# Slot attention and a mixture of experts on one core: the end of the attention stage in new written orders, and the next group's context steps one expert earlier

## The chip, the core and the metric

The kernel runs on one core of a Trainium2 chip. Its engines run side by side, each through a list of its own, and wait for each other by semaphores: TensorE (PE, matrix products; the loading of its weights is listed apart as PEld), VectorE (DVE), ScalarE (ACT), GpSimd (POOL) and SyncE (SP), which issues the transfers here. The metric is the device time of one launch in microseconds (us), the median of several runs.

## What is computed

`x` has 32 batches of 56 rows of 128; `ctx_1024` has 32 batches of 1500 rows of 128. First comes slot attention with a GRU (three iterations), then a mixture of eight experts of which each row takes two. Cut to what matters:

```
Pn = rmsnorm(P, input_norm_w); k_proj = Pn @ Wk.T; v_proj = Pn @ Wv.T
for _ in range(3):
    q_proj = rmsnorm(slots, slot_norm_w) @ Wq.T
    attn = softmax(einsum('bkd,bmd->bkm', q_proj, k_proj) * SCALE, axis=-2)
    attn = attn / (sum(attn, axis=-1, keepdims=True) + EPS)
    slots = gru_cell(einsum('bkm,bmd->bkd', attn, v_proj), slots, ...)
x = x + slots                       # P = ctx_1024, slots start as layernorm(x)
y = layernorm(x)
probs = softmax(y @ router_w.T); the two largest of eight are kept
out = x + sum over the experts e of w[e] * (gelu(y @ w1[e].T) @ w2[e].T)
```

## The kernel before

The 32 batches go through in four groups of eight (`NPAIR`, `body(i, more)`; `more` is true but for the last group). Every engine has its list written out by hand, in loops over numbered rounds; no scheduler reorders anything. A number in fp32 is carried as a high and a low half in fp16 (`HI`, `LO`), and a product takes three matmuls (`PRODUCTS`).

**Attention stage.** A group makes 24 steps: three iterations over eight batches. Step `s` is: 36 matmuls of scores on PE (`scores`), the maximum over the slots on DVE (L1032), its subtraction (L1057), the exponential on ACT (L733), the sum on DVE (L1039), scaled (L1061) and inverted (L1075), the division on POOL (L854), the high half on ACT (L719), the low half on POOL (L848), and on PE 36 and 24 matmuls into `upd_ps` (`update`, L462 and L467), the sums and their weights. The update of step `s` stands three rounds behind its scores. PE makes scores 4 after update 0. Two steps are one GRU group (`gs`, 12 per stage): DVE divides the update (L1078, L1081), PE makes the gates (`gates_of_slots` L480 from the old slots, `gates_of_updates` L488 from the update) into one bank, `gru_ps[:, 0]`, ACT takes tanh (L708, L713, L729), DVE makes `npre` (L1046, L1050) and the new slots `h` (L1065, L1071).

**From the last step to the first gelu.** The last four groups, 8 to 11, are at once the four tiles of 112 rows of the FFN. Each is turned by PE (`turn_slots`, L394), added to x with its statistics on DVE (`add_slots`, L916 to L921), has its reciprocal root on POOL (`rstd_tile`, L802, L803), is normalized on DVE (`norm_tile`, L925) and turned back (`turn_ffn_input`, L400). When all four are there, ACT copies them as `ycols` and its high half (L627, L740), DVE makes the low half (L1092), PE the router's logits (L581). DVE takes the router's maximum (L997), ACT an exponential (L742), and then ACT loads the table with gelu (L743).

**FFN.** 32 chunks, four for each expert `e`. Chunk `n` is `up` on PE (3 matmuls, L496), gelu on ACT (L751), the high half on ACT (`hid_hi`, L747, one chunk behind), the low half on DVE (`hid_lo`, L1100), and `down` on PE (12 matmuls, L509). At each expert's end DVE adds the weighted sum (L1113). `up` of chunk `n` waits for the low half of chunk `n - 3`.

**The next group's context** is prepared beside this. For each batch `b`: square on ACT (`square_ctx`, L613), sum on DVE (`sum_squares`, L883), reciprocal root and multiplication on POOL (`scale_ctx`, L788, L789, L791), high half on ACT (`rows_hi`, L618), low half on DVE (`rows_lo`, L887), and a transposing transfer. The raw rows lie in three buffers, `b % 3`, and a buffer is loaded again when `rows_lo` has split what was in it:

```
                if b >= RAW:
                    wait(sp, rows_ready, nth(j, PAIR, b - RAW + 1))
...
                sp.dma_start(ctx_raw[0:XDMA_ROWS, r], src[0:XDMA_ROWS]).then_inc(ctx_loaded[r], DMA)
```

At chunk `n`, counted as expert `e` and `c = n % 4`, the queries of the next group have fixed places too (`QUERIES_AT`, `TURN_Q_AT`, chunks 21 and 27); POOL has their reciprocal root (`first_rstd_h`, L812) between the scaling of batch 6 and that of batch 7.

## Time and profile before

| | us |
|---|---|
| median of three runs | 780.38 (779.99 to 782.31) |
| the profiled execution | 780.16 |
| its span, from the first instruction to the last | 777.6 |
| DVE busy in the span | 660.0 (85%) |
| PE busy in the span | 615.5 (79%) |
| POOL busy in the span | 512.2 (66%) |
| ACT busy in the span | 495.0 (64%) |

The profile takes one execution. Its own time is 2.6 us over its span, for what lies around the first and last instruction. A busy share is a mean over the stages: a group of eight takes some 180 us, of which 86 are attention steps, 26 the stretch to the first gelu and 68 to 69 the FFN; the last group's FFN takes 46.

### The profile page before, as it was taken

To read this page: it belongs to the slowest core of one execution; us is meant where nothing else is said; L and a number is where in the kernel's file an instruction comes from. 1 tells how busy PE (TensorE), PEld (TensorE's weight loads), DVE (VectorE), ACT (ScalarE), POOL (GpSimd) and SP (SyncE) were. 2 spreads that over 40 slices of the span, in tenths; PEclk is the share of its full clock that TensorE was granted. 3 is DMA by queue.
4 is the path that set the end of the run, shared out by engine and by line. 5 is a ranking of instruction groups with operands and counts; after the bars stand their busy time and mean duration, and the time that the engine had idled before them with its cause. 6 is when DMAs were issued, how large, how long until landed. Compare 5 with 4: busy or idle time off the path is not lost.

```text
span 777.6 us, 28408 instructions
## 1 busy us (share of the span) xinstructions
PE 615.5 (79%) x12300; PEld 531.2 (68%) x12300; DVE 660.0 (85%) x1370; ACT 495.0 (64%) x964; POOL 512.2 (66%) x434
## 2 busy tenths in 40 slices
PE   2566699986868699995777789996677779998697
PEld 1455699974545699984455689996355579997475
DVE  4777799995999889996899789998699779998565
ACT  3666366764877457764878456765786637765475
POOL 5984478887566278888467278888495458888000
PEclk9876899996898799998978889999798879999799
DMA  9673300000876900000487630000197600000000
GB/s 190 145 193 97 82 3 4 5 3 13 161 162 121 209 8 5 3 4 13 98 183 149 145 84 4 4 5 2 42 212 161 116 22 4 4 4 4 1 1 13
DMA packets 89927, 52.04 MB, mean 67 GB/s; under 512 B 75907, under 2 KB 84755, under 8 KB 89803
## 3 DMA queue, kind: packets, MB, share of 16 engines
q1 hardware_dynamic: 89803, 50.23, 30.1%
q8 instruction: 97, 1.59, 0.8%
q14 instruction: 27, 0.22, 0.1%
HBM read 30.29 MB, written 0.92 MB: 40 GB/s over the span
## 4 chain that ended last, share of the span: by engine, by line
DVE 48%; PE 20%; issue 14%; ACT 8%; POOL 6%; DMA 3%; SPq 1%; POOLq 0%; DVEq 0%; ACTq 0%
DVE score_ps L1039 8%; PE score_ps L509 6%; DVE inv_sum L1078 5%; DVE ctx_rows L887 5%; DVE soft L1057 5%; DVE top L1032 5%; DVE hidden L1100 3%; DVE ssq L883 3%; DVE rden L1075 2%; PE upd_ps L496 2%; POOL ctx_raw L791 2%; PE score_ps L496 2%; PE upd_ps L462 2%; DVE upd L1081 2%; DVE npre L1046 2%
## 5 line engine op out<-in xcount | busy, mean ns | idle before, releaser
L854 POOL TENSOR_TENSOR soft<-soft,rden 125x672 f32<-125x672 f32 x96 | 126.1, 1314 | 59.4 <-DVE rden L1075 59.2
L848 POOL TENSOR_TENSOR attn<-soft,attn 125x672 f16<-125x672 f32 x96 | 140.6, 1465 | 35.9 <-ACT attn L719 35.5
L509 PEld LDWEIGHTS score_ps<-w_t,hidden 128*128 128x128 f16 x1536 | 102.2, 105 | 88.7 <-DVE hidden L1100 74.2
L509 PE MATMUL score_ps<-w_t,hidden 128*128 128x128 f16 x1536 | 117.7, 232 | 51.7 <-DVE hidden L1100 51.1
L449 PE MATMUL score_ps<-qk,ctx_cols 128*128 128x56 f16 x3456 | 112.3, 192 | 8.8 <-DVE rden L1075 6.4
L462 PE MATMUL upd_ps<-attn,ctx_rows 126*128 126x56 f16 x3456 | 108.3, 189 | 11.8 <-POOL attn L848 11.5
L462 PEld LDWEIGHTS upd_ps<-attn,ctx_rows 126*128 126x128 f16 x3456 | 105.5, 97 | 14.3 <-POOL attn L848 13.9
L449 PEld LDWEIGHTS score_ps<-qk,ctx_cols 128*128 128x128 f16 x3456 | 103.9, 99 | 9.7 <-issue 9.0
L791 POOL TENSOR_TENSOR ctx_raw<-ctx_raw,ctx_rstd 125x1536 f32<-125x1536 f32 x32 | 101.2, 3163 | 2.5
L719 ACT CAST attn<-soft 125x672 f16<-125x672 f32 x96 | 71.6, 746 | 43.5 <-POOL soft L854 43.5
L733 ACT ACTIVATE soft<-soft 125x672 f32<-125x672 f32 x96 | 73.2, 762 | 40.0 <-DVE soft L1057 39.5
L1032 DVE TENSOR_REDUCE top<-score_ps 125x12 f32<-125x672 f32 x96 | 79.1, 824 | 14.7 <-PE score_ps L449 14.7
L887 DVE TENSOR_TENSOR ctx_rows<-ctx_raw,ctx_rows 125x1536 f16<-125x1536 f32 x32 | 81.9, 2560 | 8.9 <-ACT ctx_rows L618 8.8
L1039 DVE TENSOR_REDUCE score_ps<-soft 125x12 f32<-125x672 f32 x96 | 81.5, 849 | 0.7
L1057 DVE TENSOR_TENSOR soft<-score_ps,top 125x672 f32<-125x672 f32 x96 | 81.5, 848 | 0.3 <-issue 0.2
L467 PE MATMUL upd_ps<-attn,ones 126*128 126x56 f16 x2304 | 77.1, 189 | 0.0
L789 POOL TENSOR_TENSOR ctx_rstd<-ctx_ms,mhalf 125x12 f32<-125x12 f32 x32 | 72.9, 2277 | 2.5
L467 PEld LDWEIGHTS upd_ps<-attn,ones 126*128 126x128 f16 x2304 | 68.2, 97 | 0.0
L708 ACT ACTIVATE gates<-gru_ps,half_rz 128x112 f32<-128x112 f32 x96 | 28.8, 351 | 54.2 <-PE gru_ps L488 54.2
L613 ACT ACTIVATE ctx_cols<-ctx_raw 125x1536 f32<-125x1536 f32 x32 | 47.6, 1487 | 20.1 <-DMA ctx_raw<-in_ctx_dram 20.1
L488 PE MATMUL gru_ps<-upd,wx_t 128*128 128x112 f32 x288 | 44.2, 290 | 18.8 <-DVE upd L1081 18.8
L883 DVE TENSOR_REDUCE ssq<-ctx_cols 125x12 f32<-125x1536 f32 x32 | 55.7, 1741 | 3.0 <-ACT ctx_cols L613 2.9
(144 smaller groups left out, 1186.0 us busy)
## 6 DMA issues: line engine op xcount, KB each, us to landing
ctx_raw<-in_ctx_dram SPq DMA_DIRECT2D x32, 672.0 KB
soft<-in_L_ffn_w_dram SPq DMA_DIRECT2D x16, 256.0 KB, 4.9
ctx_raw<-in_ctx_dram SPq DMA_DIRECT2D x32, 78.0 KB
x_in<-in_x_dram SPq DMA_DIRECT2D x4, 224.0 KB, 2.6
out_dram<-acc SPq DMA_DIRECT2D x4, 224.0 KB, 2.9
ctx_cols<-ctx_rows SPq DMA_TRANSPOSE x24, 7.4
soft<-in_L_xattn_gru_wih_dram SPq DMA_DIRECT2D x1, 192.0 KB, 3.8
soft<-in_L_xattn_gru_whh_dram SPq DMA_DIRECT2D x1, 192.0 KB, 4.4
```

The source lines that it names most:

```text
L449: mm = pe.matmul(score_ps[:, 2 * (s % 2) + c // HALF, o:o + SLOTS], ctx_cols[:, b, cp, c, :], qk[:, g, qp, (b % GROUP) * SLOTS:(b % GROUP ...
L462: pe.matmul(upd_ps[:, gs % 2, o:o + SLOTS], ctx_rows[0:TPE, b, cp, c, :], attn[0:TPE, s % 3, ap, c, :], start=(c == 0 and n == 0), stop=(c ...
L467: mm = pe.matmul(upd_ps[:, gs % 2, GW + o:GW + o + SLOTS], ones16[0:TPE, :], attn[0:TPE, s % 3, ap, c, :], start=(c == 0 and ap == HI), st ...
L509: mm = pe.matmul(score_ps[:, 2 + e % 2, t * D:(t + 1) * D], hidden[:, n % HRING, hp, t * ROWS:t * ROWS + D], w2_t[:, wp, e, c * D:(c + 1) ...
L791: nc.gpsimd.tensor_tensor(rows, rows, ctx_rstd[0:TP, r].unsqueeze(2).to_broadcast([TP, CHUNKS, D]), ALU.mult).then_inc(ctx_scaled, 1)
L848: nc.gpsimd.tensor_tensor(attn[0:TP, s % 3, LO], soft[0:TP, s % 4], attn[0:TP, s % 3, HI], ALU.subtract).then_inc(attn_ready, 1)
L854: nc.gpsimd.tensor_tensor(a, a, rden[0:TP, s % 2].unsqueeze(2).to_broadcast([TP, CHUNKS, SLOTS]), ALU.mult).then_inc(soft_ready, 1)
L883: nc.vector.tensor_reduce(ssq[0:TP, b % 2], squares(b), AX_X, ALU.add).then_inc(ssq_ready, 1)
L887: nc.vector.tensor_tensor(ctx_rows[0:TP, b, LO], ctx_raw[0:TP, b % RAW], ctx_rows[0:TP, b, HI], ALU.subtract).then_inc(rows_ready, 1)
L1032: nc.vector.tensor_reduce(top[0:TP, n % 2], banks, AX_X, ALU.max).then_inc(max_ready, 1)
L1039: nc.vector.tensor_reduce(den_ps, soft[0:TP, s % 4], AX_X, ALU.add).then_inc(den_ready, 1)
L1057: nc.vector.tensor_tensor(soft[0:TP, n % 4].rearrange("p (h c) k -> p h c k", h=2), banks, tops, ALU.subtract).then_inc(shift_ready, 1)
```

## The change

**Attention steps.** `update` becomes `update_hi` and `update_lo`. The first makes the 24 products with the high half of the weights and 12 of their sums, and waits for the high half alone (`attn_hi_ready`); the second makes the other 24 and waits for the low half (`attn_ready`). In the loops they stand one behind the other.

**The end of the stage.** The round loop stops one step earlier, and what follows is written out. The gates of the last GRU group have a bank of their own, `score_ps[:, 0]`, and semaphores of their own; `z_gate` and `zh` have two buffers. The division of steps 22 and 23 is on DVE (`divide_by_sums`) and not on POOL. The last two GRU groups stand interleaved. The copies of the layernorm's output are made in two pieces, three tiles and the last one; the low half is taken from PSUM and not from `ycols`. Of the next group's context, ACT squares batches 0 to 2 here (it was 0 and 1), DVE sums 0 and 1 (1 now behind the low halves, ahead of the router), and POOL's `scale_ctx` of batch 0 is cut in two: its root (`root_ctx`) ahead of the last groups, its multiplication (`multiply_ctx`) behind the last `rstd_tile`.

**FFN.** `rows_hi` of batch 0 comes at chunk 1 (was 2), `rows_hi` of `e + 1` where that of `e` was; `rows_lo` of batch 0 at chunk 2 (was 3), that of `e + 1` where that of `e` was; `square_ctx` of `e + 3` where that of `e + 2` was; `sum_squares` of `e + 2` at `c == 1` where that of `e + 1` was at `c == 0`. POOL's `rstd_rows` comes behind the scaling of batch 3 (was 2). The loads on SP stay as they are.

```
-                wait(pe, attn_ready, nth(i, STEPS, s + 1))
+                wait(pe, attn_hi_ready, nth(i, STEPS, s + 1))
...
+            def update_lo(i, s):
+                b, gs = s % PAIR, s // GROUP
+                wait(pe, attn_ready, nth(i, STEPS, s + 1))
...
+                update_hi(i, STEPS - 4)
+                update_lo(i, STEPS - 4)
+                gates_of_slots(i, LAST)
+                gates_of_slots(i, LAST - 1)
+                update_hi(i, STEPS - 3)
+                update_lo(i, STEPS - 3)
+                update_hi(i, STEPS - 2)
+                update_hi(i, STEPS - 1)
+                update_lo(i, STEPS - 2)
+                turn_slots(i, 1)
+                update_lo(i, STEPS - 1)
+                gates_of_updates(i, LAST - 1)
+                gates_of_updates(i, LAST)
+                turn_ffn_input(i, 0)
+                turn_slots(i, 2)
+                turn_slots(i, 3)
+                turn_ffn_input(i, 1)
+                turn_ffn_input(i, 2)
+                turn_ffn_input(i, 3)
...
+                gate_tanh(i, LAST - 2)
+                gate_of_state(i, LAST - 2)
+                attn_hi(i, STEPS - 3)
+                exponentials(i, STEPS - 1)
+                halve_ghn(i, LAST)
+                candidate(i, LAST - 2)
+                halve_ghn(i, LAST - 1)
+                if more:
+                    square_ctx(i + 1, 0)
+                attn_hi(i, STEPS - 2)
+                attn_hi(i, STEPS - 1)
+                if more:
+                    square_ctx(i + 1, 1)
+                gate_tanh(i, LAST - 1)
+                gate_of_state(i, LAST - 1)
+                candidate(i, LAST - 1)
+                gate_tanh(i, LAST)
+                gate_of_state(i, LAST)
+                candidate(i, LAST)
+                if more:
+                    square_ctx(i + 1, EARLY)
...
-                        if c == 3 and EARLY <= e + 2 < PAIR:
-                            square_ctx(i + 1, e + 2)
-                        if c == 2:
-                            rows_hi(i + 1, e)
+                        if n == 1:
+                            rows_hi(i + 1, 0)
+                        if c == 2 and e + 1 < PAIR:
+                            rows_hi(i + 1, e + 1)
+                        if c == 3 and e + EARLY + 1 < PAIR:
+                            square_ctx(i + 1, e + EARLY + 1)
...
+            def divide_by_sums(i, s):
+                wait(dve, rden_ready, nth(i, STEPS, s + 1))
+                a = soft[0:TP, s % 4]
+                nc.vector.tensor_tensor(a, a, rden[0:TP, s % 2].unsqueeze(2).to_broadcast([TP, CHUNKS, SLOTS]),
+                                        ALU.mult).then_inc(soft_ready, 1)
...
+                maxima(i, STEPS - 1)
+                slot_sums(i, STEPS - 2)
+                subtract_maxima(i, STEPS - 1)
+                lower_sums(i, STEPS - 2)
+                invert_sums(i, STEPS - 2)
+                before_candidate(i, LAST - 2)
+                slot_sums(i, STEPS - 1)
+                divide_by_sums(i, STEPS - 2)
+                lower_sums(i, STEPS - 1)
+                invert_sums(i, STEPS - 1)
+                divide_by_sums(i, STEPS - 1)
+                scale_candidate(i, LAST - 2)
+                new_slots(i, LAST - 2)
+                divide_update(i, LAST - 1)
+                add_slots(i, 0)
+                if more:
+                    sum_squares(i + 1, 0)
+                divide_update(i, LAST)
+                before_candidate(i, LAST - 1)
+                add_slots(i, 1)
+                before_candidate(i, LAST)
+                scale_candidate(i, LAST - 1)
+                new_slots(i, LAST - 1)
+                norm_tile(i, 0)
+                scale_candidate(i, LAST)
+                new_slots(i, LAST)
+                add_slots(i, 2)
+                add_slots(i, 3)
+                for t in range(1, RT):
+                    norm_tile(i, t)
...
-                        if EARLY <= e + 1 < PAIR and c == 0:
-                            sum_squares(i + 1, e + 1)
-                        if e < PAIR and c == 3:
-                            rows_lo(i + 1, e)
+                        if n == 2:
+                            rows_lo(i + 1, 0)
+                        if e + EARLY < PAIR and c == 1:
+                            sum_squares(i + 1, e + EARLY)
+                        if e + 1 < PAIR and c == 3:
+                            rows_lo(i + 1, e + 1)
```

What this does to the lists is shown at three places, by the rows of the built programs (line, operation, output<-inputs, size, and the semaphores waited for).

PE at the first update of a group, before: scores of step 3, the update of step 0, scores of step 4.

```order
L449 MATMUL score_ps<-qk,ctx_cols 128x56 x35
L462 MATMUL upd_ps<-attn,ctx_rows 128x56 [waits attn_ready]
L462 MATMUL upd_ps<-attn,ctx_rows 128x56 x35
L467 MATMUL upd_ps<-attn,ones 128x56 x24
L449 MATMUL score_ps<-qk,ctx_cols 128x56 [waits cols_by_act,rden_ready,cols_by_dve,qk_ready]
```

The same place in the changed kernel:

```order
L456 MATMUL score_ps<-qk,ctx_cols 128x56 x35
L470 MATMUL upd_ps<-attn,ctx_rows 128x56 [waits attn_hi_ready]
L470 MATMUL upd_ps<-attn,ctx_rows 128x56 x23
L474 MATMUL upd_ps<-attn,ones 128x56 x12
L482 MATMUL upd_ps<-attn,ctx_rows 128x56 [waits attn_ready]
L482 MATMUL upd_ps<-attn,ctx_rows 128x56 x11
L485 MATMUL upd_ps<-attn,ones 128x56 x12
L456 MATMUL score_ps<-qk,ctx_cols 128x56 [waits cols_by_act,rden_ready,cols_by_dve,qk_ready]
```

The 60 matmuls are the same in number and size; the wait for the low half has moved from the first of them to the 37th.

POOL at the end of the attention stage, before: the last tile's rstd (`row_var`, `row_rstd`), then the context batch 1 (root and multiplication) and the start of batch 2.

```order
L802 TENSOR_TENSOR row_var<-mv,var_eps 112x1 [waits var_ready]
L803 TENSOR_TENSOR row_rstd<-row_var,mhalf 112x1 [waits pool_order]
L788 TENSOR_TENSOR ctx_ms<-ssq,ssq_eps 125x12 [waits ssq_ready]
L789 TENSOR_TENSOR ctx_rstd<-ctx_ms,mhalf 125x12 [waits pool_order]
L791 TENSOR_TENSOR ctx_raw<-ctx_raw,ctx_rstd 125x1536 [waits pool_order]
```

The same place in the changed kernel:

```order
L892 TENSOR_TENSOR row_var<-mv,var_eps 112x1 [waits var_ready]
L893 TENSOR_TENSOR row_rstd<-row_var,mhalf 112x1 [waits pool_order]
L877 TENSOR_TENSOR ctx_raw<-ctx_raw,ctx_rstd 125x1536
L872 TENSOR_TENSOR ctx_ms<-ssq,ssq_eps 125x12 [waits ssq_ready]
L873 TENSOR_TENSOR ctx_rstd<-ctx_ms,mhalf 125x12 [waits pool_order]
L877 TENSOR_TENSOR ctx_raw<-ctx_raw,ctx_rstd 125x1536 [waits pool_order]
```

The multiplication of batch 0, which stood ahead of the last two tiles, now stands right behind the last tile's rstd and waits for nothing.

ACT from the first gelu on, before: gelu 0 and 1, `hid_hi` 0, gelu 2, and so on; L618 is `rows_hi` of batch 0, L613 is `square_ctx` of batch 2.

```order
L751 ACTIVATE score_ps<-score_ps 128x448 [waits up_ready] x2
L747 CAST hidden<-score_ps 128x448 [waits gelu_ready]
L751 ACTIVATE upd_ps<-upd_ps 128x448 [waits up_ready]
L747 CAST hidden<-score_ps 128x448 [waits gelu_ready]
L618 CAST ctx_rows<-ctx_raw 125x1536 [waits ctx_scaled]
L751 ACTIVATE upd_ps<-upd_ps 128x448 [waits up_ready]
L747 CAST hidden<-upd_ps 128x448 [waits gelu_ready]
L613 ACTIVATE ctx_cols<-ctx_raw 125x1536 [waits ctx_loaded2]
L751 ACTIVATE score_ps<-score_ps 128x448 [waits up_ready]
```

The same place in the changed kernel, where L653 is `square_ctx` of batch 3:

```order
L833 ACTIVATE score_ps<-score_ps 128x448 [waits up_ready] x2
L829 CAST hidden<-score_ps 128x448 [waits gelu_ready]
L658 CAST ctx_rows<-ctx_raw 125x1536 [waits ctx_scaled]
L833 ACTIVATE upd_ps<-upd_ps 128x448 [waits up_ready]
L829 CAST hidden<-score_ps 128x448 [waits gelu_ready]
L658 CAST ctx_rows<-ctx_raw 125x1536 [waits ctx_scaled]
L833 ACTIVATE upd_ps<-upd_ps 128x448 [waits up_ready]
L829 CAST hidden<-upd_ps 128x448 [waits gelu_ready]
L653 ACTIVATE ctx_cols<-ctx_raw 125x1536 [waits ctx_loaded0]
L833 ACTIVATE score_ps<-score_ps 128x448 [waits up_ready]
```

Two `rows_hi` stand ahead of gelu 3 where one stood, and the square ahead of gelu 4 is that of batch 3, which waits for the second load of buffer 0 (`ctx_loaded0`) and not for the first load of buffer 2.

## Rows read from the trace of the kernel before

**Rows 1.** The chain that ended last, middle of the second attention stage (start, us, what).

```profile
284.34 0.87 DVE inv_sum L1078
...
291.86 0.87 DVE inv_sum L1078
```

**Rows 2.** Instructions in order of time, start of the third attention stage [idle before <-releaser].

```profile
448.36 0.75 ACT L719 CAST attn<-soft 125x672 f16<-125x672 f32 x1 [0.98 <-POOL soft L854]
...
449.18 1.46 POOL L848 TENSOR_TENSOR attn<-soft,attn 125x672 f16<-125x672 f32 x1 [0.86 <-ACT attn L719]
...
450.70 1.86 PE L462 MATMUL upd_ps<-attn,ctx_rows 126*128 126x56 f16 x36 [2.17 <-POOL attn L848]
...
452.38 1.30 PE L467 MATMUL upd_ps<-attn,ones 126*128 126x56 f16 x24
...
455.03 0.86 DVE L1032 TENSOR_REDUCE top<-score_ps 125x12 f32<-125x672 f32 x1 [2.94 <-PE score_ps L449]
```

**Rows 3.** Instructions in order of time, end of the second attention stage.

```profile
359.03 0.86 DVE L1078 RECIPROCAL inv_sum<-upd_ps 128x112 f32<-128x112 f32 x1 [1.56 <-PE upd_ps L467]
...
360.37 1.75 DVE L883 TENSOR_REDUCE ssq<-ctx_cols 125x12 f32<-125x1536 f32 x1
...
364.08 0.27 DVE L1071 TENSOR_TENSOR h<-zh,upd_ps 128x112 f32<-128x112 f32 x1
...
364.90 0.29 DVE L916 TENSOR_TENSOR acc<-gru_ps,x_in 112x128 f32<-112x128 f32 x1 [0.55 <-PE gru_ps L394]
...
365.82 0.20 POOL L802 TENSOR_TENSOR row_var<-mv,var_eps 112x1 f32<-112x1 f32 x1 [1.45 <-DVE mv L921]
...
366.68 0.35 DVE L925 TENSOR_SCALAR normed<-acc,mv,row_rstd 112x128 f32<-112x128 f32 x1 [0.71 <-POOL row_rstd L803]
...
369.85 0.19 DVE L997 TENSOR_REDUCE rs_m<-gru_ps 112x4 f32<-112x32 f32 x1 [0.66 <-PE gru_ps L581]
```

**Rows 4.** Second FFN: length; busy PE, PEld, DVE, ACT, POOL; clock, DMA share, GB/s.

```profile
371.80:440.80 69.00, 51.70 (x506) 37.29 (x505) 60.23 (x102) 52.95 (x88) 39.56 (x22) 0.87 0.70 139
```

**Rows 5.** ACT and DVE in order of time, second FFN.

```profile
377.65 0.57 ACT L751 ACTIVATE score_ps<-score_ps 128x448 f32<-128x448 f32 x1
...
377.86 1.76 DVE L887 TENSOR_TENSOR ctx_rows<-ctx_raw,ctx_rows 125x1536 f16<-125x1536 f32 x1
...
385.25 1.48 ACT L613 ACTIVATE ctx_cols<-ctx_raw 125x1536 f32<-125x1536 f32 x1 [2.51 <-DMA ctx_raw<-in_ctx_dram]
386.64 0.53 ACT L751 ACTIVATE score_ps<-score_ps 128x448 f32<-128x448 f32 x1
...
435.39 0.56 ACT L751 ACTIVATE upd_ps<-upd_ps 128x448 f32<-128x448 f32 x1
```

**Rows 6.** POOL and DVE in order of time, a low half and a normalization.

```profile
352.04 1.46 POOL L848 TENSOR_TENSOR attn<-soft,attn 125x672 f16<-125x672 f32 x1
...
352.68 0.90 DVE L925 TENSOR_SCALAR normed<-acc,mv,row_rstd 112x128 f32<-112x128 f32 x1
```

**Rows 7.** POOL and DVE in order of time, second FFN.

```profile
401.07 3.35 DVE L887 TENSOR_TENSOR ctx_rows<-ctx_raw,ctx_rows 125x1536 f16<-125x1536 f32 x1
...
410.35 2.75 POOL L791 TENSOR_TENSOR ctx_raw<-ctx_raw,ctx_rstd 125x1536 f32<-125x1536 f32 x1
...
410.45 4.26 DVE L887 TENSOR_TENSOR ctx_rows<-ctx_raw,ctx_rows 125x1536 f16<-125x1536 f32 x1
...
420.20 3.79 DVE L887 TENSOR_TENSOR ctx_rows<-ctx_raw,ctx_rows 125x1536 f16<-125x1536 f32 x1
```

**Rows 8.** POOL and DVE in order of time, late in the second FFN.

```profile
422.34 2.52 POOL L812 TENSOR_TENSOR first_rstd<-first_ms,mhalf 112x4 f32<-112x4 f32 x1
...
439.25 0.61 DVE L1100 TENSOR_TENSOR hidden<-upd_ps,hidden 128x448 f16<-128x448 f32 x1
```

**Rows 9.** ACT in order of time, the last two gelus of the fourth FFN.

```profile
768.77 0.53 ACT L751 ACTIVATE upd_ps<-upd_ps 128x448 f32<-128x448 f32 x1 [0.26 <-PE upd_ps L496]
770.00 0.53 ACT L751 ACTIVATE upd_ps<-upd_ps 128x448 f32<-128x448 f32 x1 [0.26 <-PE upd_ps L496]
```

345 lines of the change are left out of this document (203 added, 142 removed).

## The prediction, made before the changed kernel ran

> **What bounds the kernel now.** I read the busy times of the stretches first, then the chain that ended last, then the engines in order of time around the three places that the change touches. Times below are of the second group of eight batches (attention from 259.9, FFN to 440.8) unless said otherwise; the first group and the third repeat it, and the fourth has no next group behind it.
>
> In the middle of the attention stage the chain stays on VectorE (DVE): the same reciprocal comes back every 7.52 us, and two steps of DVE work fill that time [rows 1]. What other engines do there is hidden. The places where DVE itself waits are the ends of the stage. At its start, DVE waits 2.94 us for the scores of step 4, which stand on TensorE (PE) behind the first update, which waits for the low half of the attention weights from GpSimd (POOL) [rows 2]. At its end a serial chain runs through the last two GRU groups (upd, gates, tanh, candidate, h), each group behind the other, and then through the last layernorm tile to the router and the first gelu [rows 3]. In the FFN, DVE is busy 60.23 of 69.00 us, ScalarE (ACT) 52.95, PE 51.70 [rows 4]: no one is full, and the steps that prepare the next group's context (square, sum, scale, hi, lo, reload) lie on the same engines in a fixed order with the 32 chunks.
>
> **Edit 1: the update is split in a high and a low half, in all 24 steps.** The 60 matmuls of a step remain. 36 of them now wait for the high half only, which ACT finishes at 448.36 + 0.75 = 449.11, while POOL finishes the low half at 450.64 [rows 2]. PE is idle for those microseconds. The first 36 cost at the pace of the rows (36 at 1.86 us, 24 at 1.30) about 1.24 + 0.65 = 1.9 us, so they end at about 451.0, after the low half has come; the rest follows without a gap. The scores of step 4, and DVE's wait, end 450.70 - 449.15 = 1.55 us earlier. POOL's chain behind it does not move for two steps, but it is as long as a DVE step there. I take 1.5 us for each of four groups: **-6.0 us** (bounds 0, if POOL sets the next steps, and -6.2). In the middle of the stage the split is worth nothing, since DVE is the cover; if DVE were not full, it would be a gain and no loss.
>
> **Edit 2: the stretch to the first gelu.** I walked it with the durations of the rows, from DVE's 345.48, up to which the order is the old one.
> - The last two divisions move from POOL to DVE. The trace has no such division on DVE; over the same 672 elements its nearest row is 0.86 (the maximum) [rows 2], and a tensor-tensor with both inputs in SBUF takes 1.76 for 1536 elements [rows 5], so 0.8 to 0.9; I take 0.85. DVE subtracts step 23's maxima to 347.9, ACT has its exponentials at 348.9 (behind a cast), DVE sums them to 349.8 and divides step 22 to 350.6 and step 23 to 351.9. ACT has the square of context batch 0 ahead of the last two casts (to 351.5), so these end at 352.85, POOL's two low halves (1.46 each [rows 2]) at 355.1, and PE's last 24 matmuls at 356.2, against 359.03 when its reciprocal starts now [rows 3].
> - The last group's gates have a bank of their own, so its chain is only upd, gates, tanh, npre, candidate, h. From 356.2: reciprocal and product to 357.4, PE to 358.4, tanh behind group 10's candidate to 359.25, npre to 359.85, candidate to 360.25; DVE has group 10's h and one normalization ahead of the last h. I get it at 361.2, against 364.08 + 0.27 now [rows 3]: 3.2 us earlier.
> - Behind it stands more than before: the statistics of tile 2 (0.85 of the 0.92 us from L916 at 364.90 to POOL's 365.82 [rows 3]), then those of tile 3 with its rstd (1.78, to L925 at 366.68). From the turned h at 361.5 that makes 364.1.
> - POOL's next instruction is now the multiplication of context batch 0, with no wait of its own. It is a big instruction on SBUF, and such a one stops DVE: normalizing a tile took 0.90 us beside a POOL instruction that ended at 353.50, 0.08 us before it, against 0.35 alone [rows 3, 6]; and 4.26 us went to a DVE step of 1.76 that began 0.10 us after this very multiplication [rows 5, 7]. So the normalization of tile 3 ends at 364.1 + 2.75 + 0.1 = 366.9, and with turn (0.5), two copies (0.45) and the low split (0.3) the split of y is done at 368.15.
> - Then DVE sums the squares of batch 1 (1.75 [rows 3]) before it looks at the router: 369.85, which is exactly when it does now [rows 3]. From there exp, table load and gelu are as before. So the first three groups gain **0** here (bounds -2.0, if tile 3 isn't stopped: then the split of y comes 2.0 earlier; and +0.5).
> - In the fourth group there is neither multiplication nor sum: 3.2 less one tile's statistics, **-2.4 us**.
>
> The Trainium skill, "SBUF — State Buffer", section "SBUF: two separate sides", speaks against this order: it says that DVE and GpSimd share one port pair as an exclusive lock, which goes to whichever starts first for its whole instruction. The trace agrees in both rows named (0.08 us after the other's end). By that rule the term is 0; without it, it would be -6.0 for three groups.
>
> **Edit 3: the context steps in the FFN come one expert earlier.** The square of batch 3 is now ACT's last item before gelu 4; it was the last before gelu 8 (the rows of the order in the section on the change). It needs batch 3 in buffer 0, which is loaded only after DVE has split batch 0 (rows_lo). That order has moved by one chunk only: from DVE's chunk 3 to chunk 2. From the start of that split to the square it takes 385.25 - 377.86 = 7.4 us now [rows 5].
> - New: hid_lo 0 at 373.3; the small router steps behind it are held to about 375.2 by the multiplication of batch 1 (the sum at 369.85, a root of about 2.5 as in [rows 8], 2.75), and end at 375.9; the sum of batch 2 to 377.6; hid_lo 1 and six router steps to 379.4; rows_lo 0 from 379.4. The square of batch 3 starts at 379.4 + 7.4 = 386.8, and gelu 4 at about 388.1. Now gelu 4 starts at 377.65 and gelu 8, behind that square, at 386.64 [rows 5].
> - So ACT waits from 377.7 to 386.8, some 9 us, PE and DVE run dry behind it, and the kernel stands where it stood, 1.5 us later and with four chunks fewer done. **+1.5.**
> - The pattern of four chunks with one batch goes on as before (gelu 8 to gelu 31: 48.8 us [rows 5]). Three of eight rows_lo lose the port to POOL now (3.35, 4.26 and 3.79 [rows 7]: 6.1 us over 1.76 in all). The sum stands one chunk nearer to rows_lo (0.55), so that DVE would come first more often; part of these waits is hidden by PE and ACT. I take **-2.0** of -6.1.
> - The scaling of batch 7 on POOL now queues behind first_rstd, which is bound to chunk 22: 2.52 us [rows 8], and ACT needs it at chunk 26, not 30: **+2.7** (bounds 0 and +4).
> - Four chunks without context work remain at the end. Such chunks take 770.00 - 768.77 = 1.24 us in the fourth group [rows 9]: **+5.0** (to 10 at a low clock of PE).
> - hid_lo 31, at 439.25 now [rows 8], no longer stands behind a rows_lo; I take 1.0 of that step's 1.76 [rows 5], since ACT's table load hides the rest: **-1.0.**
>
> Sum of an FFN: +6.2 us, and **+18.6** for three (bounds of one: about -0.6 with all port waits gone and none new, +9.5). The fourth has no context steps.
>
> **Sum.** -6.0 + 0 - 2.4 + 18.6 = +10.2 us on the profiled execution's 780.16 us (span 777.6), which lies 0.2 us under the median of 780.38: **790.5 us**.
>
> **Rivals.**
> - *DVE keeps the port and the FFN wins it back* (faster). If rows_lo comes first each time, all 6.1 us go, and the scaling of batch 7 is in time: an FFN is 1.5 - 6.1 + 5.0 - 1.0 = -0.6, the sum -10.2, 770 us. It decides from an FFN below +2.0 on. For it: DVE is the busiest engine there. Against it: ACT's idle microseconds come back only if ACT and PE aren't the next limit, and both are busy three quarters of the FFN [rows 4].
> - *Tile 3 isn't stopped*: -6.0 more, 784.5 us. For it: DVE's instruction is small and the two are released within 0.1 us; against it [rows 6, 7].
> - *The split update brings nothing*, as POOL sets steps 4 and 5: 796.5 us.
> - *The FFN's stall costs more*: PE cold after 4 us without work, and the normalization of the next x blocked in turn: FFN +9.5, 800 us.
>
> **How the numbers follow.** Forecast 0.58 (its own range 785 to 797), tile 3 free 0.13, FFN won back 0.12, split worth nothing 0.08, stall dearer 0.09. A measurement here tells 0.3%, 2.3 us, from no change. Faster by that: the second case and a thin tail, 0.13; within: 0.07; slower: 0.80. The range leaves out the far half of the cases at both ends: 776 to 801.
>
> **What the profile will show.** Right: ACT's square of a batch in the first chunks idles some 9 us before it, by the DMA; gelu 4 comes some 16 us after the start of the FFN; DVE's wait for the scores of step 4 is about 1.4 us; the normalization of three tiles is some 3 us long in three groups and short in the fourth; the last four chunks run at 1.24 us. Wrong: if rows_lo and multiplications no longer meet and the chunks between go at under 1.9 us each, the FFN isn't longer and the forecast falls.

## The result and the profile after

The changed kernel takes **792.41 us** (median of 4 runs, 791.11 to 793.60), the kernel before 781.35 us (median of 4, 779.99 to 784.81): a ratio of **1.015**, 95% interval 1.0115 to 1.0185. It is slower by 11.1 us where 10.2 were forecast (790.5 us, range 776 to 801).

Where the time went is best read from two marks that both kernels have in every group: DVE's first maximum of the attention stage, and the end of ACT's table load, at which the first gelu starts. The four attention stages run from the first mark to the second, the FFNs from the second to the next first. All are from one profiled execution each (spans 777.6 and 791.2 us).

| us | before | after | difference | forecast |
|---|---|---|---|---|
| prologue, to the first maximum | 80.79 | 82.67 | +1.9 | 0 |
| attention stages 1 to 3 | 110.50, 110.18, 110.50 | 108.33, 107.64, 109.31 | -2.2, -2.5, -1.2 | -1.5 each |
| attention stage 4 | 109.64 | 104.35 | -5.3 | -3.9 |
| FFNs 1 to 3 | 70.35, 70.56, 69.36 | 78.05, 77.66, 77.42 | +7.7, +7.1, +8.1 | +6.2 each |
| FFN 4 | 45.72 | 45.77 | 0 | 0 |

The prologue's code is untouched; in the traces of the other kernels with three context buffers it runs from 81.78 to 83.31 us, so that the 80.79 of before is a short one, and some 2 us of the difference of the two spans (13.6) are no effect of the change. Sizes below therefore lean on the timed ratios, and on a profile where a stage shows the same thing three times.

**Attention.** The wait of [rows 2] is nearly gone. In order of time, start of the third attention stage of the changed kernel:

```profile
461.14 1.46 POOL L932 TENSOR_TENSOR attn<-soft,attn 125x672 f16<-125x672 f32 x1 [0.86 <-ACT attn L761]
...
462.66 0.48 PE L482 MATMUL upd_ps<-attn,ctx_rows 126*128 126x56 f16 x12 [0.44 <-POOL attn L932]
...
464.42 0.86 DVE L1136 TENSOR_REDUCE top<-score_ps 125x12 f32<-125x672 f32 x1 [0.38 <-PE score_ps L456]
```

PE still waits for POOL's low half, but 0.44 us and not 2.17, since 36 of the 60 matmuls are done by then. DVE's wait for the scores of step 4 is 0.38 us here. This stage still gains least, and the trace shows where: a few rows on, PE stops for 2.19 us, released by nothing that the profile shows (`issue`).

```profile
466.98 0.59 PE L500 MATMUL gru_ps<-h,wh_t 128*128 128x112 f32 x3 [2.19 <-issue]
```

As it begins, between 464.4 and 465.8, the queue that brings instructions moves one packet of 0.02 MB. The trace of every kernel with edit 1 has such a stop early in the third attention stage (0.8 to 2.8 us), several have one in the second too; the two kernels without edit 1 (before and ffn_alone below) have none there. That PE waited for its own code is likely, and not shown.

The end of the second stage answers to [rows 3]:

```profile
355.41 0.85 DVE L1162 TENSOR_TENSOR soft<-soft,rden 125x672 f32<-125x672 f32 x1
...
366.20 0.27 DVE L1189 TENSOR_TENSOR h<-zh,upd_ps 128x112 f32<-128x112 f32 x1
...
369.06 2.75 POOL L877 TENSOR_TENSOR ctx_raw<-ctx_raw,ctx_rstd 125x1536 f32<-125x1536 f32 x1
369.12 2.77 DVE L1027 TENSOR_SCALAR normed<-acc,mv,row_rstd 112x128 f32<-112x128 f32 x1 [0.43 <-POOL row_rstd L893]
...
373.06 1.74 DVE L985 TENSOR_REDUCE ssq<-ctx_cols 125x12 f32<-125x1536 f32 x1
374.72 0.18 DVE L1099 TENSOR_REDUCE rs_m<-gru_ps 112x4 f32<-112x32 f32 x1
```

The division on DVE costs the 0.85 us that were taken for it. The normalization of tile 3 is released 0.06 us behind the start of POOL's multiplication and ends with it, 2.77 us for 0.35; then comes the sum, then the router. From the last h to the router's maximum it is 8.5 us here and 5.8 in [rows 3]. In the fourth group, without multiplication and sum:

```profile
738.23 0.27 DVE L1189 TENSOR_TENSOR h<-zh,upd_ps 128x112 f32<-128x112 f32 x1
...
741.15 0.35 DVE L1027 TENSOR_SCALAR normed<-acc,mv,row_rstd 112x128 f32<-112x128 f32 x1 [0.43 <-POOL row_rstd L893]
...
743.46 0.19 DVE L1099 TENSOR_REDUCE rs_m<-gru_ps 112x4 f32<-112x32 f32 x1 [0.69 <-PE gru_ps L621]
```

**FFN.** ACT, DVE and SP in order of time, second FFN of the changed kernel; these answer to [rows 5] and [rows 8]:

```profile
376.70 0.96 ACT L833 ACTIVATE score_ps<-score_ps 128x448 f32<-128x448 f32 x2
...
384.57 1.76 DVE L989 TENSOR_TENSOR ctx_rows<-ctx_raw,ctx_rows 125x1536 f16<-125x1536 f32 x1
...
386.36 0.33 SPq L301 DMA_DIRECT2D ctx_raw<-in_ctx_dram  x1
...
392.22 1.48 ACT L653 ACTIVATE ctx_cols<-ctx_raw 125x1536 f32<-125x1536 f32 x1 [9.54 <-DMA ctx_raw<-in_ctx_dram]
...
393.61 0.53 ACT L833 ACTIVATE score_ps<-score_ps 128x448 f32<-128x448 f32 x1
...
439.74 1.47 ACT L658 CAST ctx_rows<-ctx_raw 125x1536 f16<-125x1536 f32 x1 [2.50 <-POOL ctx_raw L877]
...
442.12 0.56 ACT L833 ACTIVATE upd_ps<-upd_ps 128x448 f32<-128x448 f32 x1
```

Gelu 4 (393.61) starts 16.9 us after gelu 0. The chain behind the wait reads in four rows: DVE splits batch 0 at 384.57, SP reloads its buffer at 386.36, ACT's square gets the data at 392.22, and the gelu stands behind the square. The same FFN by windows (length, then busy us of PE, PEld, DVE, ACT, POOL, the granted clock, DMA share, GB/s), to be held beside [rows 4]:

```profile
376.70:454.35 77.65, 52.11 (x533) 36.88 (x530) 63.03 (x106) 51.88 (x86) 40.87 (x23) 0.84 0.65 132
376.70:393.60 16.90, 6.86 (x50) 3.63 (x47) 12.34 (x19) 7.36 (x10) 9.42 (x5) 0.70 0.42 82
393.60:442.10 48.50, 34.57 (x347) 24.94 (x347) 42.79 (x70) 37.31 (x64) 31.45 (x18) 0.88 0.80 165
442.10:448.90 6.80, 6.60 (x56) 4.86 (x57) 3.50 (x5) 4.44 (x11) 0.00 (x0) 0.75 0.37 70
```

The busy times of PE, ACT and POOL moved by 0.4 to 1.3 us and DVE's by 2.8; the added time is idle time, most of it in the first 16.9 us (ACT 7.36 and PE 6.86 us busy). Over the whole program ACT's squares wait 38.9 us for the reload (20.1 before), its hi casts 14.5 us for POOL (3.8 before); DVE's low halves fall from 2560 to 2105 ns in the mean, DVE's wait for scores from 14.7 to 4.1 us.

### The profile page after: what moved, and what is told of

It is laid out like the page before. It is cut to its first block, busy times and chain, and to the rows that moved or that the text cites. A ratio compares the mean times of both kernels' runs of the same rounds, so it can differ in the third digit from the quotient of the medians.

```text
span 791.2 us, 28468 instructions
## 1 busy us (share of the span) xinstructions
PE 615.8 (78%) x12300; PEld 528.4 (67%) x12300; DVE 671.0 (85%) x1382; ACT 495.9 (63%) x972; POOL 495.3 (63%) x426
## 4 chain that ended last, share of the span: by engine, by line
DVE 43%; PE 17%; issue 14%; POOL 10%; ACT 10%; DMA 6%; SPq 1%; DVEq 0%; POOLq 0%; ACTq 0%
DVE score_ps L1147 7%; PE score_ps L532 5%; DVE soft L1142 4%; DVE top L1136 4%; DVE inv_sum L1194 4%; DMA ctx_raw<-in_ctx_dram 4%; DVE ssq L985 3%; DVE ctx_rows L989 3%; POOL ctx_raw L877 3%; DVE rden L1157 2%; POOL attn L932 2%; PE upd_ps L519 2%; POOL ctx_rstd L873 2%; POOL soft L948 2%; PE score_ps L519 2%
## 5 line engine op out<-in xcount | busy, mean ns | idle before, releaser
L948 POOL TENSOR_TENSOR soft<-soft,rden 125x672 f32<-125x672 f32 x88 | 115.4, 1312 | 74.6 <-DVE rden L1157 74.6
L456 PE MATMUL score_ps<-qk,ctx_cols 128*128 128x56 f16 x3456 | 105.6, 187 | 11.2 <-DVE rden L1157 6.8
L456 PEld LDWEIGHTS score_ps<-qk,ctx_cols 128*128 128x128 f16 x3456 | 97.0, 96 | 12.5 <-issue 10.4
L761 ACT CAST attn<-soft 125x672 f16<-125x672 f32 x96 | 71.2, 745 | 44.4 <-POOL soft L948 42.8
L470 PE MATMUL upd_ps<-attn,ctx_rows 126*128 126x56 f16 x2304 | 77.0, 188 | 8.1 <-ACT attn L761 4.3
L470 PEld LDWEIGHTS upd_ps<-attn,ctx_rows 126*128 126x128 f16 x2304 | 74.8, 97 | 9.3 <-ACT attn L761 7.6
L989 DVE TENSOR_TENSOR ctx_rows<-ctx_raw,ctx_rows 125x1536 f16<-125x1536 f32 x32 | 67.3, 2105 | 10.2 <-ACT ctx_rows L658 10.0
L873 POOL TENSOR_TENSOR ctx_rstd<-ctx_ms,mhalf 125x12 f32<-125x12 f32 x32 | 72.7, 2272 | 2.5
L653 ACT ACTIVATE ctx_cols<-ctx_raw 125x1536 f32<-125x1536 f32 x32 | 47.5, 1484 | 38.9 <-DMA ctx_raw<-in_ctx_dram 38.9
L1266 DVE TENSOR_TENSOR hidden<-upd_ps,hidden 128x448 f16<-128x448 f32 x64 | 39.4, 617 | 27.9 <-ACT hidden L829 27.6
L1266 DVE TENSOR_TENSOR hidden<-score_ps,hidden 128x448 f16<-128x448 f32 x64 | 39.3, 617 | 26.0 <-ACT hidden L829 25.9
L985 DVE TENSOR_REDUCE ssq<-ctx_cols 125x12 f32<-125x1536 f32 x32 | 55.7, 1740 | 3.8 <-ACT ctx_cols L653 3.5
L519 PE MATMUL score_ps<-ycols,w_t 128*128 128x448 f16 x192 | 56.7, 417 | 0.0
L658 ACT CAST ctx_rows<-ctx_raw 125x1536 f16<-125x1536 f32 x32 | 47.2, 1476 | 14.6 <-POOL ctx_raw L877 14.5
```

Source lines behind the costliest of these rows:

```text
L456: mm = pe.matmul(score_ps[:, 2 * (s % 2) + c // HALF, o:o + SLOTS], ctx_cols[:, b, cp, c, :], qk[:, g, qp, (b % GROUP) * SLOTS:(b % GROUP ...
L470: pe.matmul(upd_ps[:, gs % 2, o:o + SLOTS], ctx_rows[0:TPE, b, cp, c, :], attn[0:TPE, s % 3, HI, c, :], start=(s % GROUP == 0 and c == 0 a ...
L519: mm = pe.matmul(up_home(n), w1_t[:, wp, e, c * D:(c + 1) * D], ycols16[:, yp, :], start=(k == 0), stop=(k == 2))
L873: chain.link(nc.gpsimd.tensor_tensor(ctx_rstd[0:TP, r], ctx_ms[0:TP, r], mhalf[0:TP, :], ALU.pow))
L948: nc.gpsimd.tensor_tensor(a, a, rden[0:TP, s % 2].unsqueeze(2).to_broadcast([TP, CHUNKS, SLOTS]), ALU.mult).then_inc(soft_ready, 1)
L989: nc.vector.tensor_tensor(ctx_rows[0:TP, b, LO], ctx_raw[0:TP, b % RAW], ctx_rows[0:TP, b, HI], ALU.subtract).then_inc(rows_ready, 1)
```

## The experiments

Each was timed in five rounds beside the kernel before. Changes in us are ratio differences times 781. "The changed kernel" is the base unless said otherwise.

| run | median us | ratio to before, 95% |
|---|---|---|
| split_alone | 778.79 | 0.9954 (0.9930 to 0.9978) |
| ffn_alone | 799.43 | 1.0225 (1.0189 to 1.0261) |
| old_ffn | 773.73 | 0.9903 (0.9872 to 0.9934) |
| mult_late | 787.60 | 1.0085 (1.0061 to 1.0110) |
| square_late | 789.37 | 1.0103 (1.0071 to 1.0136) |
| raw4 | 788.22 | 1.0079 (1.0050 to 1.0109) |
| rstd_late | 788.98 | 1.0081 (1.0052 to 1.0111) |
| old_ffn_mult_late | 770.18 | 0.9849 (0.9824 to 0.9873) |
| raw4_mult_late | 780.54 | 0.9996 (0.9977 to 1.0015) |
| sum_behind | 768.63 | 0.9835 (0.9802 to 0.9869) |
| raw4_old | 773.04 | 0.9897 (0.9863 to 0.9931) |
| raw4_sum | 771.60 | 0.9859 (0.9819 to 0.9900) |

To place what a run moved inside an FFN, this table cuts the three FFNs of its profile at ACT's gelus (starts, means of three FFNs, us; "end" is DVE's next first maximum):

| | 0 to 4 | 4 to 8 | 8 to 27 | 27 to 31 | 31 to end | sum |
|---|---|---|---|---|---|---|
| before | 5.8 | 9.0 | 40.2 | 7.8 | 7.2 | 70.1 |
| after | 16.6 | 6.7 | 41.8 | 7.1 | 5.5 | 77.7 |
| ffn_alone | 15.5 | 6.7 | 41.8 | 6.3 | 5.5 | 75.9 |
| old_ffn | 5.8 | 10.1 | 39.8 | 8.4 | 7.0 | 71.2 |
| square_late | 5.9 | 12.2 | 45.7 | 6.8 | 5.5 | 76.0 |
| raw4 | 7.3 | 12.6 | 41.6 | 5.8 | 5.5 | 72.7 |
| rstd_late | 16.6 | 7.0 | 41.3 | 5.8 | 5.5 | 76.2 |

### One edit at a time: split_alone, ffn_alone, old_ffn

split_alone is the kernel before with edit 1 alone:

```diff
-                        update(i, n - LAG)
+                        update_hi(i, n - LAG)
+                        update_lo(i, n - LAG)
...
```

> The kernel before with edit 1 alone (the update's matmuls in a high and a low half, all 24 steps). My theory: DVE's wait for the scores of step 4 falls from 2.9 us to 1.4 or less in each of four attention stages and nothing else moves: 1.5 us each or a little more, -6.0 us, 775.3 us beside 781.35. Rival: POOL's low half sets the steps behind step 4 and the gain is eaten before the stage ends: 781 us, with the attention stages as long as before (110.5, 110.2, 110.5, 109.6 us from the first maximum to the first gelu).

-3.6 us against the kernel before (interval -5.5 to -1.7), so the rival is out, and the size is below mine. The profile shows the mechanism: DVE's waits for scores fall from 14.7 to 6.7 us over four stages, and the stages are 1.7, 1.3, 0.6 and 1.7 us shorter than before (in a profiled execution of 774.81 us, the lowest of its twelve times). Step 4 comes 1.3 to 2.8 us earlier, but in no kernel with the split does step 7 start sooner than 22.1 us after the stage's first maximum, where it was 23.8 to 24.2: of a stage, 1.7 to 2.1 us can be won. The second and the third stage win less, and in both PE stops as it did above, for 0.91 and 0.80 us.

old_ffn undoes edit 3 on ACT, DVE and POOL; on ACT, for one:

```diff
-                        if n == 1:
-                            rows_hi(i + 1, 0)
-                        if c == 2 and e + 1 < PAIR:
-                            rows_hi(i + 1, e + 1)
-                        if c == 3 and e + EARLY + 1 < PAIR:
-                            square_ctx(i + 1, e + EARLY + 1)
+                        if c == 3 and EARLY <= e + 2 < PAIR:
+                            square_ctx(i + 1, e + 2)
+                        if c == 2:
+                            rows_hi(i + 1, e)
```

> The changed kernel with edit 3 undone: the context steps of the FFN stage (ACT's squares, hi casts, DVE's sums and low halves, POOL's statistics of the next x) stand where they stood before; edits 1 and 2 stay. My theory: edit 3 alone makes the kernel slower; the three FFN stages, 77.4 to 78.1 us now, go back to about 70, so 792.4 - 22.9 = 769.5 us (up to 772). Rival: part of the longer FFN comes from what edit 2 leaves at its start (POOL's multiplication and the sum of batch 1 just ahead of the router), so that it stays: FFN stages of 73 us or more, 778 us or more.

773.73 us: 19.3 us under the changed kernel, and the FFNs are back at 71.4, 72.4 and 69.8 us. The time lies between the two expectations, nearer to mine; the FFNs are 1.1 us longer in the mean than in the kernel before, which is what is left for the rival. So edit 3 is the loss, and the other two edits together are a gain of 7.6 us. ffn_alone does the reverse, edit 3 alone on the kernel before (the same lines with - and + exchanged, and the square of batch 2 ahead of the copies of ycols):

> The kernel before with edit 3 alone (context steps of the FFN stage one expert earlier; the update and the stretch to the first gelu as before). My theory: edit 3 costs 6 to 7.5 us in each of three FFN stages wherever it stands, so 781 + 19 = 800 us (797 to 804). Rival: it costs that much only together with edit 2, whose order puts batch 0's multiplication and batch 1's sum just ahead of the router; then here 790 us or less.

+17.6 us (14.8 to 20.4), with FFNs of 76.0, 74.9 and 76.7 us: the loss doesn't need edit 2.

### The normalization that POOL stops: mult_late

```diff
                 if more:
+                    wait(pool, y_split, nth(i, 2, 2))
                     multiply_ctx(0)
```

> The changed kernel, with POOL's multiplication of context batch 0 waiting until DVE has split y (one wait added, nothing else). My theory: that multiplication holds DVE's normalization of tile 3 for 2.77 us in three of four groups; without it the normalization takes about 0.35, so the first gelu comes 2.0 to 2.5 us earlier in three groups: 785 to 786.5 us. Rival 1: another DVE instruction is held in its place (the sum of batch 1, 1.74 us now): the attention stretches stay at 107.6 to 109.3 us and the time at 792. Rival 2: the gain is there up to the first gelu but the FFN, whose gelu 4 waits for batch 3, gives it back: stretches 2 us shorter, FFN stages of 80 us, time 792.

The attention stages 1 to 3 are 105.93, 106.36 and 106.81 us, 2.4, 1.3 and 2.5 shorter; the FFNs stay in sum (77.67, 77.95, 77.24; gelus 0 to 4 take 1.0 us more, and chunks 27 to 31 1.0 less); the time falls by 5.1 us to 787.60, a microsecond less than I expected. In order of time, second group of this kernel:

```profile
366.59 0.34 DVE L1028 TENSOR_SCALAR normed<-acc,mv,row_rstd 112x128 f32<-112x128 f32 x1 [0.44 <-POOL row_rstd L893]
...
368.11 1.74 DVE L986 TENSOR_REDUCE ssq<-ctx_cols 125x12 f32<-125x1536 f32 x1
368.27 2.75 POOL L877 TENSOR_TENSOR ctx_raw<-ctx_raw,ctx_rstd 125x1536 f32<-125x1536 f32 x1 [1.72 <-DVE ycols L1257]
369.77 0.18 DVE L1100 TENSOR_REDUCE rs_m<-gru_ps 112x4 f32<-112x32 f32 x1
...
373.63 2.75 POOL L877 TENSOR_TENSOR ctx_raw<-ctx_raw,ctx_rstd 125x1536 f32<-125x1536 f32 x1
...
374.02 2.41 DVE L1110 TENSOR_TENSOR rs_k<-rs_p,rs_m 112x32 f32<-112x32 f32 x1
```

The same normalization takes 0.34 us once no multiplication lies beside it. The lost time was the meeting and nothing else. The sum runs beside the multiplication at its usual 1.74 us (rival 1 is out), but a router step of 32 elements a row is now held 2.41 us by the multiplication of batch 1 (1.36 in the changed kernel). The second stage, which gains least, has one more stop of PE, of 1.45 us.

### The wait for batch 3: square_late, raw4, raw4_mult_late

square_late moves the squares of batches 3 to 7 two chunks back, the sums one:

```diff
-                        if c == 3 and e + EARLY + 1 < PAIR:
-                            square_ctx(i + 1, e + EARLY + 1)
+                        if e >= 1 and c == 1 and e + EARLY < PAIR:
+                            square_ctx(i + 1, e + EARLY)
...
-                        if e + EARLY < PAIR and c == 1:
+                        if e + EARLY < PAIR and c == 2:
```

> The changed kernel with ACT's squares of context batches 3 to 7 two chunks later (behind gelu 5 and not ahead of gelu 4, and so on), and DVE's sums one chunk later; the rest of edit 3 stays. My theory: ACT's wait of 9 us for batch 3 is what the FFN lost at its start; two chunks of gelu and cast (about 2 us of ACT, some 2.5 us of PE and DVE work) go into it, so an FFN is 2 to 4 us shorter: 780 to 786 us. Rival: the pace is set by the chain of the context batches themselves (reload, square, sum, root, multiplication, cast, low half), not by the chunks that stand behind it; then what gelus 4 and 5 gain is lost again by gelu 28, and the time stays at 792 or rises.

789.37 us, -3.7, hardly clear of the two intervals: mostly the rival. Gelus 0 to 4 win back all 10.7 us, and 5.5 of them are lost between gelus 4 and 8 (ACT now waits 5.91 us for the same reload there) and 3.9 between 8 and 27. Whoever moves the square also moves sum, root, multiplication and cast of that batch.

raw4 gives the raw context a fourth buffer, so that batch 3 needs no reload in the FFN:

```diff
-RAW = 3
+RAW = 4
...
             load_ctx(0, 2)
+            load_ctx(0, 3)
```

> The changed kernel with four raw context buffers and not three (the fourth is loaded in the attention stage too; one more load in the prologue); all orders stay. My theory: ACT's 9.5 us wait in front of gelu 4 is the reload of buffer 0 alone; with a buffer of its own batch 3 is there, gelu 4 comes 7 to 8 us after gelu 0 and not 16.9, the four chunks without context work at the end now count as time gained earlier, and an FFN takes 70 to 72 us where it takes 77.7: 770 to 776 us. Rival: the pace is set by the chain of the context batches (sum, root, multiplication, cast, low half at some 8.5 us a batch), which starts at the same time as now; the wait only moves to ACT's casts behind POOL, an FFN takes 75 us or more, 785 us or more.

The FFNs come out nearly as I thought and the time as the rival said. The FFNs of the profile are 73.5, 72.3 and 72.2 us, 5 us shorter each; the time falls only by 5.5 us, where these three FFNs alone would give 15. The profiled execution (783.14 us) is the fastest of seven (up to 789.94). Its second attention stage is 4.4 us longer than the changed kernel's: PE stops for 3.48 us in the middle of the scores of step 5, again released by nothing that the profile shows. That accounts for a part; the rest stays open. What the FFN shows is that the wait for the reload was only the first in a row. In order of time, second FFN of raw4:

```profile
383.33 1.48 ACT L654 ACTIVATE ctx_cols<-ctx_raw 125x1536 f32<-125x1536 f32 x1
384.71 0.53 ACT L834 ACTIVATE score_ps<-score_ps 128x448 f32<-128x448 f32 x1
...
386.26 3.43 POOL L878 TENSOR_TENSOR ctx_raw<-ctx_raw,ctx_rstd 125x1536 f32<-125x1536 f32 x1
...
387.53 2.21 DVE L1122 TENSOR_TENSOR mix<-rs,rs_z 112x32 f32<-112x32 f32 x1
...
388.93 1.33 PE L520 MATMUL upd_ps<-ycols,w_t 128*128 128x448 f16 x3
...
390.29 0.53 ACT L834 ACTIVATE upd_ps<-upd_ps 128x448 f32<-128x448 f32 x1 [2.57 <-PE upd_ps L520]
...
394.97 0.53 ACT L834 ACTIVATE upd_ps<-upd_ps 128x448 f32<-128x448 f32 x1 [2.33 <-PE upd_ps L520]
```

The square is there at 383.33 without a wait, gelu 4 at 384.71, 7.3 us after gelu 0. Then POOL's multiplication of batch 2 holds a router step (2.21 us for 0.18), DVE is busy for 12.33 of the 12.50 us of this stretch, PE runs dry behind it, and its three matmuls of a chunk take 1.33 us, where they take 0.73 late in the same FFN. The windows of the stretches 4 to 8 and 27 to 31 show the granted clock that goes with it, 0.52 and 1.00:

```profile
384.70:397.20 12.50, 9.44 (x63) 6.27 (x61) 12.33 (x18) 6.56 (x11) 7.40 (x5) 0.52 0.81 169
...
438.90:444.30 5.40, 5.11 (x56) 3.76 (x57) 3.68 (x5) 4.42 (x11) 0.00 (x0) 1.00 0.17 32
```

So 5.9 of the 9.3 us that gelus 0 to 4 gain are lost between gelus 4 and 8.

> The changed kernel with four raw context buffers and with POOL's multiplication of batch 0 waiting for the split of y. My theory: the two gains add up, 5 us under the run with four buffers alone, 765 to 771 us, perhaps the fastest of all. Rival: with batch 3 there early the FFN's start hangs on POOL, and the later multiplication costs there what it gains ahead of the first gelu: the same as with four buffers alone.

780.54 us, 12.0 under the changed kernel and 6.5 under raw4: the two gains add up (5.5 and 5.1 alone), but the level that I expected was built on raw4's 770, which didn't come. The FFNs of this profile are 74.8 to 76.0 us, 2.6 longer than raw4's; 1.4 of that lies in the stretch 27 to 31 (7.2 us for 5.8), which raw4's profile ran at a granted clock of 1.00 in two of three FFNs. Beside mult_late time and trace agree: the fourth buffer is worth 7.0 us there, and 2.3 us in each of three FFNs.

### The end of the FFN: rstd_late

```diff
-                        if e == EXPERTS - 2:
+                        if e == EXPERTS - 1:
                             first_rstd_h(i + 1)
```

> The changed kernel with POOL's first_rstd behind the scaling of batch 7 and not ahead of it. My theory: the scaling of batch 7 stood behind first_rstd, which waits for the first queries (5.1 us of POOL idle); ACT's wait of 2.5 us for that batch at chunk 26 goes, ACT's scaling of the queries waits at most 1 us instead, an FFN is 1.5 to 2.5 us shorter: 785 to 788 us. Rival: that wait covers time that PE or the next query matmuls need anyway, or first_rstd, now behind 5 us of scaling, stops ACT for as long: 792 us or more.

788.98 us, -5.4, 1.8 for an FFN: the size is near what I expected, the way is not. ACT's wait for batch 7 doesn't go (1.83 us in the second FFN for 2.50), because the multiplication now meets a low half of DVE and takes 3.87 us. What shrinks most is the stretch 27 to 31, 7.1 to 5.8. In this kernel the window of that stretch in the second FFN has the same 56 matmuls as the last of the changed kernel's windows above, at a clock of 1.00 where that had 0.75:

```profile
438.70:444.10 5.40, 5.12 (x56) 3.76 (x57) 3.70 (x5) 4.42 (x11) 0.00 (x0) 1.00 0.17 33
```

PE's idle time in front of it is 2.54 us here and 3.20 in the changed kernel, but that alone doesn't decide the clock: ffn_alone has the same 3.20 us in its second FFN, and 1.00 behind it.

```profile
443.39 0.61 PE L424 MATMUL gru_ps<-ident,normed 112*128 112x112 f32 x4 [3.20 <-ACT normed L660]
443.20:448.60 5.40, 5.10 (x56) 3.75 (x57) 3.68 (x5) 4.42 (x10) 0.00 (x0) 1.00 0.16 32
```

And the third FFN of rstd_late has 2.54 us of idle PE and 0.75. So what the stretch 27 to 31 lost here may be the edit's or chance.

### Versions meant to be faster: old_ffn_mult_late, sum_behind, raw4_old, raw4_sum

The first joins the edits of old_ffn and mult_late. The second, besides, takes the sum from ahead of the router and puts it behind the router's shifted logits:

```diff
                 nc.vector.tensor_tensor(rs_z[:], logits, wide(rs_m[:]), ALU.subtract).then_inc(router_shift, 1)
+                if more:
+                    sum_squares(i + 1, 1)
                 wait(dve, router_exp, nth(i, 1, 1))
```

The third and the fourth add raw4's buffer to the first and to the second.

> The changed kernel with edit 3 undone and with POOL's multiplication of batch 0 waiting for the split of y. My theory: the two are independent, so 773.7 - 5.1 = 768.6 us, with stretches from the first maximum to the first gelu of about 106 us in three groups and FFN stages of 70 to 72 us; a version faster than the kernel before by 1.6%. Rival: with the FFN order of before, whose first steps start at the first gelu, the later multiplication makes the cast and low half of batch 0 late, and the FFN stages grow by 2 us each: 773.7 us.

> The changed kernel with edit 3 undone, the multiplication of batch 0 behind the split of y, and DVE's sum of batch 1 behind the router's shifted logits and not ahead of its maximum. My theory: the router's maximum waits for that sum by about 1.0 us (it comes 0.69 us behind the split of y in the fourth group and 1.74 us behind it in the others), so the first gelu comes 1.0 us earlier in three groups and the multiplication of batch 1 starts too late to hold the router's first comparison: 765 to 768 us beside 770.2. Rival: the multiplication of batch 1, later by the same microsecond, holds the next small router step or the low half of batch 0 instead, and the FFN gives the gain back: 770 us.

> The changed kernel with edit 3 undone, the multiplication of batch 0 behind the split of y, and four raw context buffers. My theory: in the old order ACT waits 18.9 us for reloads in three FFN stages, of which a buffer more saves most, but part of that wait covers DVE; 1 to 3 us for an FFN: 761 to 767 us. Rival: the old order already leaves time for the reload, and the chain of the context batches and the meetings of POOL's multiplications with DVE set the pace: 769 to 771 us.

> All three together: edit 3 undone, the multiplication of batch 0 behind the split of y, the sum of batch 1 behind the router's shifted logits, four raw context buffers. My theory: the gains add up, 758 to 765 us, the fastest of all. Rival: each only moves the meetings of POOL and DVE, 768 to 771 us.

old_ffn_mult_late: 770.18 us, 4.2 under old_ffn, 1.5% faster than the kernel before, and near my expectation. A part is the rival's: the three stages are 7.5 us shorter in sum than old_ffn's, and the FFNs 3.3 us longer. sum_behind shortens the attention stages by another 1.2 us (104.68, 104.53 and 105.97, for 105.95, 105.84 and 107.19); its time, 768.63 us, is the lowest of all, but 1.1 us from old_ffn_mult_late is within the intervals, so that theory and rival stay undecided. In order of time, second group: the router's maximum now waits 0.69 us for PE's logits, as in the fourth group of the changed kernel, and not for the sum; and the multiplication of batch 1 holds a later router step:

```profile
363.20 0.19 DVE L1096 TENSOR_REDUCE rs_m<-gru_ps 112x4 f32<-112x32 f32 x1 [0.69 <-PE gru_ps L621]
...
368.13 2.70 DVE L1111 TENSOR_TENSOR rs<-rs_k,rs_m 112x32 f32<-112x32 f32 x1
```

The fourth buffer brings nothing in the old order: 773.04 and 771.60 us, with FFNs of 72.1 us in the mean for 72.3 (raw4_old beside old_ffn_mult_late). It isn't that the old order leaves time for the reload: of the 18.9 us that ACT waits for it, 7.4 lie in the prologue and 11.6 in the three FFNs, and in raw4_old the 11.6 are gone. Gelus 4 to 8 come 2.2 us sooner, and the stretches from 8 to 31 lose it again, as the second half of the rival would have it.

## Why the prediction was right, step by step

- **Edit 1, -6.0 us.** The mechanism is right: DVE's wait for the scores of step 4 falls from 2.94 to between 0.4 and 1.7 us. The term was too large: -3.6 alone (-5.5 to -1.7). The 1.5 us of a stage are there where nothing disturbs it (1.7 in the first and in the fourth); the second and the third win 1.3 and 0.6. What I left out is that PE, no longer held by POOL at the start, stops there for another reason (0.91 and 0.80 us in split_alone, 2.19 in the third stage of the changed kernel).
- **Edit 2, first three groups, 0.** Right, and for the reason given. From split_alone to old_ffn these stages change by -0.5, -1.0 and +0.4 us. Without the meeting they gain 2.1 in the mean (mult_late), where "-2.0, if tile 3 isn't stopped" stood. Here the Trainium skill, "SBUF — State Buffer", section "SBUF: two separate sides", had spoken against the order, and the run agrees: 2.77 us beside the multiplication, 0.34 without.
- **Edit 2, fourth group, -2.4.** Measured -3.7 (107.99 to 104.29). The chain to the last h came out as walked; the step "less one tile's statistics" failed: from the last h to the router's maximum it is 5.23 us, not 5.77 + 0.85. What I left out here, though the walk of the first three groups has it, is that three tiles are copied and split while the fourth is on its way, so that behind the last transpose stand 112 columns and not 448 (0.25, 0.26 and 0.28 us for 0.53, 0.54 and 0.63).
- **Edit 3, +18.6.** 17.6 alone and 19.3 undone. Its parts for an FFN, read from the changed kernel beside the kernel before:
  - The stall, +1.5 forecast, is +1.0, +2.1 and +2.2 (gelu 0 to gelu 4 now against gelu 0 to gelu 8 before). ACT's wait is 9.54 us where "some 9" stood, and gelu 4 comes 16.9 us after gelu 0 for "some 16".
  - The pattern of seven batches, -2.0 + 2.7 = +0.7, is +0.5 (48.5 from gelu 4 to gelu 27 now, 48.0 from gelu 8 to gelu 31 before). Both of its terms have the right sign and were too large: the first 19 chunks are 0.7 us shorter (39.5 for 40.2), though DVE's low halves lost 4.7 us in each FFN and ACT's casts waited 3.6 us more for POOL, and the four chunks behind them, where batch 7 comes late, are 1.2 longer (9.0 for 7.8). Batch 7 does queue behind first_rstd, but in the second FFN that is a wait of POOL for the queries, 5.13 us, and 1.01 for the instruction, not the 2.52 that was taken.
  - The four chunks at the end, +5.0, are +7.1: 6.75 to 7.85 us at granted clocks of 0.75 to 0.62, where the same stretch takes 5.4 at 1.00. A low clock was in the bounds and not in the term.
  - The step behind the last gelu, -1.0, is -1.8.
  - These parts make 7.6 us for an FFN. Beside old_ffn, which shares edits 1 and 2, they are +0.7, +0.3, +7.1 and -1.6, in sum 6.5, three times which is the 19.3 of the times.
- **The sum.** That edit 3 loses some 18 us and edits 1 and 2 win less than half of it back is what was forecast, and the runs show it. That the total is within 1 us is luck: edit 1 fell 2.4 us short, the fourth group won 1.3 more, and in the FFN, read beside old_ffn, an end that is 2.1 us dearer stands against a stall, a pattern and a last step that are 0.8, 0.4 and 0.6 cheaper.
- **The rivals.** "DVE keeps the port and the FFN wins it back" failed as its "against" said: the port waits did shrink, by 4.7 us an FFN where 6.1 had been counted, and the FFN got no shorter. "The split brings nothing" lies outside split_alone's interval. "The FFN's stall costs more": both of its signs are in the trace (the clock at 0.70 in the stall, and the normalization of the next x, 3.54 us for four tiles beside a multiplication, 1.10 in the kernel before), but they stayed inside the pattern's 48.5 us. The FFN came out between the forecast and this rival, by the clock at its end.

Open is how the 5.5 us of raw4 fit its shorter FFNs, and what decides PE's clock in the stretch 27 to 31.

## What to carry to other kernels

A step that is put earlier on an engine that works in order gains only if what releases it moves as far; here the square moved by four chunks and the low half that frees its buffer by one, and every gelu behind the square paid the difference. A buffer of its own moved most of that wait on to the next links (a DVE that is full, with a step held by POOL's multiplication, and PE at a lower clock), so walk the whole chain before moving one of them. A big GpSimd instruction without a wait of its own is best given one that keeps it away from a small VectorE step on the critical path: that one line was worth 4 to 5 us.
